# A two-layer recurrence on one core: chunk work on GpSimd, gates in the order i, g, f, o, and the first gate's columns added ahead of the second layer's scan

### Which function is being tuned?

```python
def _L0_cond_ref(x, h0, Wx, Wh, b):
    xW = jnp.einsum('ntd,dk->ntk', x, Wx) + b
    def step(carry, xw_t):                 # carry: h0, zeros
        prev_h, prev_c = carry
        a = xw_t + prev_h @ Wh             # 4 x 256 columns: i, f, o, g
        i, f, o = (sigmoid(a[:, n*256:(n+1)*256]) for n in range(3))
        g = jnp.tanh(a[:, 768:])
        next_c = f * prev_c + i * g
        next_h = o * jnp.tanh(next_c)
        return ((next_h, next_c), next_h)
    ...
def _L1_cond_ref(x, h0, w_W, w_b, wx_W, wx_b, wh_W, wh_b):
    def step(h, x_t):
        fused = jax.nn.sigmoid(jnp.concatenate([x_t, h], axis=-1) @ w_W + w_b)
        hidden_state, output_state = jnp.split(fused, 2, axis=-1)
        memory_state = x_t @ wx_W + wx_b + hidden_state * (h @ wh_W + wh_b)
        h_new = output_state * h + (1.0 - output_state) * jnp.tanh(memory_state)
        return (h_new, h_new)
    ...
x = x + _L0_cond_ref(x, cond_1024, ...)
x = x + _L1_cond_ref(x, cond_1024, ...)
```

### What was edited?

The splits of x and of the second layer's input, the residual sum between the layers and the output sum go from VectorE and ScalarE to GpSimd; x is split in groups of four chunks. The first layer's gates are computed in the order i, g, f, o in place of g, i, f, o, on TensorE, VectorE and ScalarE. VectorE adds i's columns ahead of the second layer's scan (`second_state`). The groups of sums lie in other PSUM banks: i has a bank of its own, o shares one with the candidate terms. On TensorE most bias and input matmuls of a slot now stand between the first layer's and the second layer's recurrent matmuls, and four or eight at the end of the slot.

```diff
--- before.py
+++ after.py
@@ layout of the PSUM banks @@
-        GROUPS = ("g", "hid", "i", "cand", "mem", "f", "out", "o")
+        GROUPS = ("g", "hid", "f", "out", "o", "cand", "mem", "i")
...
-        b_im = [bank(f"b_i_mem{i}") for i in range(2)]
-        b_fo = [bank(f"b_f_out{i}") for i in range(2)]
-        b_o = [bank(f"b_o{i}") for i in range(2)]
+        b_fu = [bank(f"b_f_out{i}") for i in range(2)]
+        b_om = [bank(f"b_o_mem{i}") for i in range(2)]
+        b_i = [bank(f"b_i{i}") for i in range(2)]
...
-        FIRST = 4 * CH
+        FIRST = 8 * CH
@@ GpSimd @@
+            def steps(t, n):
+                return t.rearrange("p (t k b) -> p t k b", t=n, k=K)
+
+            def part(t, par, q):
+                return t[:, par, :, :, :, q].rearrange("p k t b -> p t k b")
+
+            def split(from_, scaled, parts, par, n, count, up, hi, done):
+                pool.tensor_scalar_mul(scaled[:, :], from_, VS).then_inc(up, 1)
+                pool.wait_ge(up, count)
+                for k in range(K):
+                    ins = pool.tensor_copy(parts[:, par, k, :, :, 0], steps(scaled[:, :], n)[:, :, k])
+                ins.then_inc(hi, 1)
+                pool.wait_ge(hi, count)
+                for k in range(K):
+                    ins = pool.tensor_tensor(parts[:, par, k, :, :, 1], steps(scaled[:, :], n)[:, :, k],
+                                             parts[:, par, k, :, :, 0], ALU.subtract)
+                ins.then_inc(done, 1)
+
+            def x_group(g):
+                split(xs[:, g * XG * S:(g + 1) * XG * S], x_scaled, x_parts, g % 2, XG, g + 1, x_up, x_hi, x_split)
+
+            pool.wait_ge(chosen_ready, 6)
+            pool.wait_ge(dma_x0, 16)
+            x_group(0)
+            for c in range(1, CHUNKS + 3):
+                if c <= CHUNKS:
+                    pool.wait_ge(h0_whole, c * CH)
+                    pool.tensor_tensor(chunk(c - 1), h0_all[:, (c - 1) % 2 * CH:(c - 1) % 2 * CH + CH].rearrange("p t s -> p (t s)"),
+                                       chunk(c - 1), ALU.add).then_inc(x1_sum, 1)
+                    pool.wait_ge(x1_sum, c)
+                    split(chunk(c - 1), x1_scaled, x1_parts, (c - 1) % 2, CH, c, x1_up, x1_hi, x1_split)
+                if c % GROUP == 1 and c // GROUP + 1 < CHUNKS // GROUP:
+                    if c == 1:
+                        pool.wait_ge(dma_x, 16)
+                    x_group(c // GROUP + 1)
+                if c >= 3:
+                    pool.wait_ge(h1_whole, (c - 2) * CH)
+                    first = ((c - 3) * CH + LAG) % RING
+                    pool.tensor_tensor(chunk(c - 3).rearrange("p (t s) -> p t s", t=CH), h1_all[:, first:first + CH, :, 1],
+                                       chunk(c - 3).rearrange("p (t s) -> p t s", t=CH), ALU.add).then_inc(out_ready, 1)
+
         @block.scalar
         def _(act):
-            def x_high(c):
-                act.activation(part(x_parts, c % 2, 0), by_half(chunk(c)), ACT.Copy, scale=VS).then_inc(x_hi, 1)
-
-            act.wait_ge(dma_x0, 16)
-            for c in range(2):
-                x_high(c)
             for n in ORDER:
                 act.wait_ge(dma_w[n], 16)
                 act.activation(wparts[n][:, 0], staged(n), ACT.Copy, scale=WS).then_inc(hi_ready, 1)
...
                 u = t - LAG
                 c, tt = t // CH, t % CH
                 if t < STEPS:
+                    act.wait_ge(z_i_ready, t + 1)
+                    act.activation(i_gate[:, :], z_i[:, :], ACT.Sigmoid, scale=1 / ACC)
                     act.wait_ge(z_g_ready, t + 1)
-                    act.activation(g_new[:, :], z_g[:, :], ACT.Tanh, scale=1 / ACC)
-                    act.wait_ge(z_i_ready, t + 1)
-                    act.activation(i_gate[:, :], z_i[:, :], ACT.Sigmoid, scale=1 / ACC).then_inc(i_ready, 1)
+                    act.activation(g_new[:, :], z_g[:, :], ACT.Tanh, scale=1 / ACC).then_inc(g_ready, 1)
                     act.wait_ge(z_f_ready, t + 1)
                     act.activation(odd(f_pairs), z_f[:, :], ACT.Sigmoid, scale=1 / ACC).then_inc(cell_terms, 1)
                     act.wait_ge(z_o_ready, t + 1)
...
                     act.activation(odd(keep_pairs), z_out[:, :], ACT.Sigmoid, scale=-1 / ACC).then_inc(keep_ready, 1)
                     act.wait_ge(mem_ready, u + 1)
                     act.activation(even(mix_pairs), fourth(mem, 3), ACT.Tanh, scale=-1 / ACC).then_inc(mix_terms, 1)
-                if t == FIRST - 2 * CH:
-                    act.wait_ge(dma_x, 16)
-                if tt == 1 and c + 2 < CHUNKS:
-                    x_high(c + 2)
-                if tt == 0 and 1 <= c <= CHUNKS:
-                    act.wait_ge(x1_sum, c)
-                    act.activation(part(x1_parts, (c - 1) % 2, 0), by_half(chunk(c - 1)), ACT.Copy,
-                                   scale=VS).then_inc(x1_hi, 1)
 
             for t in range(SLOTS):
                 slot(t)
...
@@ VectorE: split_low, x_low and result, and their calls for the first chunks, are removed @@
             def slot(t):
                 u = t - LAG
                 i0 = t % RING
                 c, tt = t // CH, t % CH
                 p0, p1 = c % 2, (c - LAG // CH) % 2
-                if t == FIRST - 2 * CH:
-                    dve.wait_ge(dma_x, 16)
                 l0, l1 = t < STEPS, 0 <= u
+
+                if l0 and tt == 0 and c >= 2:
+                    dve.wait_ge(x1_sum, c - 1)
+                if u > 0 and (u - 1) % CH == 0 and (u - 1) // CH >= 2:
+                    dve.wait_ge(out_ready, (u - 1) // CH - 1)
+                if l0:
+                    dve.wait_ge(i_summed, t + 1)
+                    add_parts(z_i, s_i[p0][:, tt], z_i_ready)
                 if 0 < u:
                     second_state(u - 1)
                 if l0:
...
                 if 0 < u:
                     second_high(u - 1)
                 if l0:
-                    dve.wait_ge(i_summed, t + 1)
-                    add_parts(z_i, s_i[p0][:, tt], z_i_ready)
+                    dve.wait_ge(f_summed, t + 1)
+                    add_parts(z_f, s_f[p0][:, tt], z_f_ready)
                 if 0 < u:
                     second_low(u - 1)
                 if l0:
-                    dve.wait_ge(f_summed, t + 1)
-                    add_parts(z_f, s_f[p0][:, tt], z_f_ready)
-                    dve.wait_ge(i_ready, t + 1)
+                    dve.wait_ge(g_ready, t + 1)
                     V.tensor_tensor(cell_pairs[t % 2][:, 1:1 + 2 * S].rearrange("p (s two) -> p s two", two=2)[:, :, 1],
                                     i_gate[:, :], g_new[:, :], ALU.mult).then_inc(cell_terms, 1)
                     dve.wait_ge(o_summed, t + 1)
...
                                            in1=h1_all[:, (t - 1) % RING, :, 1], op0=ALU.subtract,
                                            op1=ALU.mult).then_inc(mix_terms, 1)
 
-                if tt == 0 and 1 <= c <= CHUNKS:
-                    if c == CHUNKS:
-                        dve.wait_ge(h0_whole, STEPS)
-                    V.tensor_tensor(chunk(c - 1), h0_all[:, (c - 1) % 2 * CH:(c - 1) % 2 * CH + CH].rearrange("p t s -> p (t s)"),
-                                    chunk(c - 1), ALU.add).then_inc(x1_sum, 1)
-                if tt == 1 and 1 <= c <= CHUNKS:
-                    dve.wait_ge(x1_hi, c)
-                    split_low(x1_parts, (c - 1) % 2, c - 1).then_inc(x1_split, 1)
-                if tt == 2 and c + 2 < CHUNKS:
-                    x_low(c + 2)
-                if tt == 2 and 3 <= c:
-                    result(c - 3)
-
             for t in range(SLOTS):
                 slot(t)
             second_state(STEPS - 1)
-            dve.wait_ge(h1_whole, STEPS)
-            result(CHUNKS - 1)
 
         @block.tensor
         def _(pe):
...
                     sums, j, m = rows[n // PER]
                     q, k = n % PER // K, n % K
                     mm(sums[:, :, j], tile(matrix, q, k, m), values[:, k])
+
+            def x_of(c):
+                return x_parts[:, c // GROUP % 2, :, c % GROUP * CH:(c % GROUP + 1) * CH]
 
 
-            inputs(first_layer(0), "wx0", x_parts[:, 0], 0, M0 * PER)
+            inputs(first_layer(0), "wx0", x_of(0), 0, M0 * PER)
...
                 more = c + 1 < CHUNKS
                 have_x1 = 1 <= c <= CHUNKS
 
+                def first_inputs(lo, hi):
+                    if more:
+                        pe.wait_ge(x_split, (c + 1) // GROUP + 1)
+                        inputs(first_layer(other), "wx0", x_of(c + 1), lo, hi)
+
+                def second_inputs(lo, hi):
+                    if have_x1:
+                        if c == 1:
+                            pe.wait_ge(lo_ready, 3)
+                        pe.wait_ge(x1_split, c)
+                        inputs(second_layer(other), "wx1", x1_parts[:, other], lo, hi)
+
                 if t < STEPS:
                     if t > 0:
                         pe.wait_ge(h0_ready, t)
```

(82 more changed lines are left out.)

### What did one profiled run look like?

One profiled execution on the slowest core, in us unless ns is written; L12 is line 12 of the kernel. 1 busy time (PEld: TensorE's weight loads), 2 busy tenths in 40 slices (PEclk: granted clock), 3 DMA queues, 4 the chain that ended last, 5 costly groups with the idle time before them and its releaser, 6 DMA issues.

```text
span 1331.8 us, 86652 instructions
## 1 busy us (share of the span) xinstructions
PE 1166.1 (88%) x36360; PEld 1040.3 (78%) x36360; DVE 1157.1 (87%) x8976; ACT 888.8 (67%) x4358; POOL 4.9 (0%) x18
## 2 busy tenths in 40 slices
PE   4889888888888988888898888888888888888985
PEld 3788777877887887887887787788878877877875
DVE  5888888888888888888888888888888888888886
ACT  4666666666666666666666666666666666666664
POOL 1000000000000000000000000000000000000000
PEclk7999999999999999999999999999999999999996
DMA  5000000000000000000000000000000000000000
GB/s 238 4 8 9 4 9 8 8 8 8 4 8 8 8 9 8 4 8 8 8 9 4 9 8 8 9 8 5 8 8 8 8 8 4 9 8 8 8 4 11
DMA packets 6070, 17.62 MB, mean 13 GB/s; under 512 B 784, under 2 KB 5040, under 8 KB 5296
## 3 DMA queue, kind: packets, MB, share of 16 engines
q1 hardware_dynamic: 5680, 12.09, 2.4%
HBM read 7.89 MB, written 4.19 MB: 9 GB/s over the span
## 4 chain that ended last, share of the span: by engine, by line
DVE 59%; ACT 35%; issue 4%; PE 1%; DMA 0%; SPq 0%; ACTq 0%; DVEq 0%
ACT i_gate L236 9%; ACT o_gate L240 8%; ACT g_new L234 8%; DVE mem L384 8%; DVE h_all L317 7%; ACT t_cell L242 7%; DVE h_parts L372 7%; DVE cell_pairs L359 7%; DVE mix_pairs L388 4%; DVE h_parts L380 4%; DVE z_o L282 4%; DVE x_parts L277 4%; DVE z_out L282 4%; DVE z_g L282 4%; DVE h_all L374 3%
## 5 line engine op out<-in xcount | busy, mean ns | idle before, releaser
L414 PE MATMUL b_g_hid<-h_parts,wh_parts 128*128 128x32 f16 x8192 | 373.6, 178 | 150.4 <-DVE h_parts L327 87.2
L414 PEld LDWEIGHTS b_g_hid<-h_parts,wh_parts 128*128 128x128 f16 x8192 | 274.3, 96 | 247.8 <-DVE h_parts L327 146.8
L414 PE MATMUL b_f_out<-h_parts,wh_parts 128*128 128x32 f16 x8192 | 360.0, 176 | 0.0
L414 PE MATMUL b_i_mem<-h_parts,wh_parts 128*128 128x32 f16 x8192 | 360.0, 176 | 0.0
L414 PEld LDWEIGHTS b_i_mem<-h_parts,wh_parts 128*128 128x128 f16 x8192 | 277.4, 96 | 0.0
L414 PEld LDWEIGHTS b_f_out<-h_parts,wh_parts 128*128 128x128 f16 x8192 | 277.3, 96 | 0.0
L248 ACT ACTIVATE keep_pairs<-z_out 128x16 f32<-128x16 f32 x512 | 111.5, 218 | 154.5 <-DVE z_out L282 154.5
L234 ACT ACTIVATE g_new<-z_g 128x16 f32<-128x16 f32 x512 | 110.4, 216 | 150.0 <-DVE z_g L282 145.7
L372 DVE SCALAR_TENSOR_TENSOR h_parts<-o_gate,t_cell 128x16 f16<-128x16 f32 x512 | 91.9, 179 | 103.1 <-ACT t_cell L242 103.1
L414 PE MATMUL b_o<-h_parts,wh_parts 128*128 128x32 f16 x4096 | 179.9, 176 | 0.0
L240 ACT ACTIVATE o_gate<-z_o 128x16 f32<-128x16 f32 x512 | 110.3, 215 | 61.0 <-DVE z_o L282 0.4
(11 more groups left out here) (55 smaller groups left out, 1964.4 us busy)
## 6 DMA issues: line engine op xcount, KB each, us to landing
out<-xs SPq DMA_DIRECT2D x32, 128.0 KB, 1.7
xs<-x SPq DMA_DIRECT2D x1, 3968.0 KB, 17.2
stage<-wx SPq DMA_DIRECT2D x1, 1024.0 KB, 4.8
stage<-wh SPq DMA_DIRECT2D x1, 1024.0 KB, 5.4
stage<-wx SPq DMA_DIRECT2D x1, 768.0 KB, 6.8
stage<-wh SPq DMA_DIRECT2D x1, 768.0 KB, 8.2
xs<-x SPq DMA_DIRECT2D x1, 128.0 KB, 4.8
bias<-biases SPq DMA_DIRECT2D x2, 8.0 KB, 4.0
```

The costliest lines, as they stand in the source:

```text
L414: return nc.tensor.matmul(o, w, rhs, start=start, stop=True, skip_group_check=True)
```

### How fast was the old version?

| what | value |
|---|---|
| median of the runs | 1336.84 us |
| the profiled execution's own time | 1333.53 us |
| its span | 1331.8 us |
| mean granted TensorE clock | 0.985 |
| TensorE matmul busy | 1166.1 us (88%) |
| VectorE busy | 1157.1 us (87%) |
| ScalarE busy | 888.8 us (67%) |
| GpSimd busy | 4.9 us, 18 instructions |
| chain that ended last | VectorE 59%, ScalarE 35%, issue 4%, TensorE 1% |

### What happened to the run time?

New time over old: 0.9601, so faster.

The changed kernel takes 1283.55 us (median of 4 runs, 1283.11 to 1283.77) against 1336.93 us before in the same comparison: the ratio is 0.9601, with a 95% interval of 0.9585 to 0.9618. The span of the profiled execution is 1281.1 us, its own time 1283.11 us.

What follows compares the result with a forecast made beforehand. Bound by a VectorE-ScalarE loop closing once per slot, not by TensorE. Gains of 67 and 14 us against 10 us for bias matmuls summed to 1266 us; forecast 1264 us, between 1222 and 1318 us.

Steps and rivals of the forecast that it cites:

- An ordinary slot gets shorter by 0.13 us: VectorE-ScalarE loop of each slot: first gate's columns added earlier bring the product forward 0.13 us, 67 us over 512 slots.
- the forecast's timeline: Predicted starts within a slot: i's columns 603.93, scan 604.05, g's columns 604.19, product near 604.63 us.
- the first columns ahead of the scan: VectorE's queue: i's columns need no longer wait behind the second layer's scan, so the product moves 0.16 us at best.
- g's columns at once behind the scan: VectorE's queue in a slot: scan at about 604.05 us, then g's columns at 604.19 us.
- The chunk work that leaves VectorE gives back 14 us: VectorE, one slot of four: low parts of the split and output sum leave, 0.11 us each time, 14 us in all.
- The bias matmuls ahead of hid cost 10 us: TensorE, one slot of four: bias matmuls now ahead of hid cost about 0.08 us, 10 us in all.
- GpSimd could delay VectorE: Strongest counter-case: GpSimd's operations delay VectorE's, losing a fifth of 5.2 us per chunk; some 130 us, time about 1396 us.

### Why was the prediction right, and what it got wrong?

Forecast were 1264 us, between 1222 and 1318; 1283.55 us were measured. The direction and the range were right, the gain was 53 us instead of 73.

The main cause of the measured gain is the order of VectorE's operations within a slot. With that order alone put back, the changed kernel took 1353.11 us, slower than the kernel before; with that order alone put into the kernel before, it took 1303.22 us instead of 1334.54. A slot is a loop through VectorE, ScalarE and back, and the product of the first two gates starts about 0.46 us after VectorE adds the second gate's columns, in every kernel that was looked at. The change brings those columns forward, so the product starts 0.98 us after the slot's last operation of the second layer instead of 1.12 us, and a slot without chunk work lasts 2.36 us instead of 2.50. The old and the new order differ also in the place of the second layer's low part, which no run moved by itself; ScalarE starts f straight behind the second gate in both kernels, so f's columns, which the low part stood ahead of, were not waited for.

The parts of the change do not simply add up. With VectorE's old order, all the rest of the change takes 1353.11 us, as long as the move of the chunk work alone into the kernel before (1353.62 us): without VectorE's order the new order on TensorE and of the gates gains nothing. VectorE's order is worth 31 us in the kernel before and about 70 us in the changed kernel (1353.11 to 1283.55 us).

Point by point:

- *An ordinary slot gets shorter by 0.13 us.* Right; it was 0.14 us, and the forecast's timeline came out: counted from the mix terms of the second layer, i's columns, the scan, g's columns and the product came within 0.03 us of their forecast places in the ordinary slot (the product 0.98 us behind the mix terms, 0.96 us forecast). But the step that I named as the reason, the first columns ahead of the scan, is the smaller part. With i's columns put behind the scan, the kernel took 1292.90 us, only 9 us more, because g's columns still stood ahead of the high part of the second layer's state. In the old order that operation stood between the first and the second columns. The forecast's own sum had it (g's columns at once behind the scan), but laid it to the first gate.

- *The chunk work that leaves VectorE gives back 14 us.* Wrong as a balance, and the largest error in the sum. With the chunk work left on VectorE and ScalarE and everything else as changed, the kernel took 1278.18 us, so GpSimd's part of the change costs 5.4 us. The work did leave the third slot (2.49 to 2.35 us), but more came in elsewhere: VectorE now has to wait for GpSimd (the waits that cost 9 us, below), and GpSimd's large splits hold VectorE up in one slot of sixteen (2.63 us instead of 2.36). Moved alone into the kernel before, the chunk work made it slower by 17 us. The work had cost little where it was (0.11 us in one slot of four), since most of it stood in time in which VectorE waits for the next matmuls or for ScalarE.

- *The second waits were not seen.* Twice in a chunk the addition of i's columns waits for GpSimd as well as for TensorE. Both conditions had been met for 8.5 us or more, and still the operation started 0.07 us later. With the waits moved to an operation that had none, the kernel took 1274.33 us, 9.2 us less. Of the two, one lies behind TensorE's bias matmuls and costs nothing.

- *The bias matmuls ahead of hid cost 10 us.* Undersized as a cost, and half the story. In the changed kernel with the chunk work left on VectorE and ScalarE, a chunk's first slot is 2.47 us where an ordinary one is 2.36, so 0.11 us or 14 us in all; there VectorE's first operation on h0 starts 0.16 us behind ScalarE's tanh instead of 0.03, right behind the columns that wait for TensorE. But the new TensorE order seems also to be what lets the shorter loop run in that slot: in the kernel before with VectorE's order alone, TensorE is at biases and input products when h0 is ready, and the slot lasts 2.68 us. From 2.68 to 2.47 us is 0.21 x 128 = 27 us of the gain. The two kernels differ also in the gates' order and the banks, and no run separates the three. The forecast counted its 0.13 us in this slot too, without asking whether TensorE would be ready; that this went well was luck, since the forecast took TensorE's new order for a cost alone. In the kernel before, the same matmuls made the first gate's matmuls about 0.12 us late as well (2.62 us from one slot's first matmul to the next instead of 2.50), but behind the scan it went unseen.

- *GpSimd could delay VectorE.* Right in kind, small in size: about 10 us (0.27 us in one slot and 0.05 us in the slot ahead of it, in each of some 31 groups of sixteen slots), not 130. The trace of the changed kernel, VectorE and GpSimd beside each other in that slot:

```profile
611.29 0.84 POOL L221 TENSOR_SCALAR x_scaled<-xs 128x256 f32<-128x256 f32 x1
...
611.78 0.17 DVE L385 TENSOR_TENSOR h_all<-o_gate,t_cell 128x16 f32<-128x16 f32 x1
...
612.87 0.87 POOL L228 TENSOR_TENSOR x_parts<-x_scaled,x_parts 128x128 f16<-128x128 f32 x2
...
613.05 0.31 DVE L335 TENSOR_SCALAR h_parts<-h_all 128x16 f16<-128x16 f32 x1
...
613.39 0.38 DVE L339 SCALAR_TENSOR_TENSOR h_parts<-h_all,h_parts 128x16 f16<-128x16 f32 x1
```

The two operations of VectorE that take 0.18 us in most slots take 0.31 and 0.38 us beside GpSimd's subtraction. The Trainium skill (SBUF — State Buffer, Who interferes with whom) says that a VectorE instruction with two SBUF inputs contends with a GpSimd instruction that reads SBUF. The trace agrees for the operation that takes 0.38 us, which reads two SBUF tensors beside the subtraction. The one that takes 0.31 us reads one, so the sentence does not cover it. The trace does not agree for GpSimd's scaling of 256 columns, beside which a product of two SBUF tensors took its usual 0.17 us; there the measurement decides.

The terms as measured, from the slots: 512 x 0.14 = 72 us for the ordinary slot and 14 us for the chunk work that left the third slot, less 14 us for the biases, 9 us for the paid wait and 10 us for GpSimd's large splits, make 53 us; the forecast had 67, 14 and -10 us, and nothing in its sum for the last two.

Put together in the order in which the runs add them, per chunk of four slots, the order on VectorE takes 10.11 to 9.87 us, the order on TensorE (with the gates' order and the banks, which were not run by themselves) to 9.67 us, and GpSimd's part back up to 9.70 us. With 128 chunks that makes 31, 26 and -5 us; the runs gave 31, 25 and -5 (the second across two comparisons whose runs of the kernel before differ by 1.9 us).

### What carries over to other kernels?

Where two recurrences share an engine, find the operation whose distance to the closing product is the same in every trace, and ask what stands ahead of it in the queue: here one operation of the other layer cost 0.1 us in each of 512 slots. Work that stands in an engine's waiting time is nearly free there, and moving it to an idle engine brings new waits; a wait that is always met still cost time here where the operation had one already and was on the loop, so hang it on an operation that has none. When a loop gets shorter, look again at what the other engines have queued at its closing point.

### What did the runs show of the hardware?

- A second wait that was already met delayed VectorE's column sums by about 0.07 us: in the changed kernel i's columns start 0.40 us after their first matmul in slots with one wait and 0.47 us in those with two (605.43 - 605.03 and, in the second slot, 603.07 - 602.60). With the second waits moved to another operation it is 0.40 us in all four slots. The starts in the first and the second slot, from VectorE's timeline of the changed kernel:

```profile
600.59 0.19 DVE L301 TENSOR_REDUCE z_i<-b_i 128x16 f32<-128x32 f32 x1 [0.18 <-PE b_i L410]
...
603.07 0.19 DVE L301 TENSOR_REDUCE z_i<-b_i 128x16 f32<-128x32 f32 x1 [0.18 <-PE b_i L410]
```

- GpSimd's operations on 64 columns took 0.32 to 0.37 us in the changed kernel (the sums and the scaling) where VectorE's sum of the same shape took 0.22 us in the kernel before; GpSimd's scaling of 256 columns took 0.85 us. GpSimd's durations in these records are rough.
